# Two gated cross-attention blocks on one core: first key rows ahead of most query rows, and the pieces of all turns placed anew

## The chip, the cores and the metric

The kernel is one program on one core of a Trainium2 chip. The metric is the device time of one execution in microseconds, median of several runs; lower is better.

## What is computed

Two blocks, one after the other, on `x` of 16 batches x 256 tokens x 128 channels, with a context `ctx_512` of 16 x 1601 x 64. All weights are dense float32. Cut to what matters:

```
def layer0_attention(x, ctx):                 # 16 heads of 8 channels
    att  = softmax(causal(q(x) @ k(x).T) * scale) @ v(x)       # 256 x 256
    att += softmax((qc(x) @ kc(ctx).T) * scale) @ vc(ctx)      # 256 x 1601
    return att @ Wp + bp
def layer0_ffn(x):                            # 128 -> 512 -> 128, ternary weights
    h = bitlinear(x, norm1_w, w1)             # rmsnorm, 8-bit activations
    return bitlinear(act_scale * relu(h) ** 2 + act_bias, norm2_w, w2)
def layer1_attention(x, ctx):                 # softmax(q(x) @ k(ctx).T) @ v(ctx) @ Wo
def layer1_ffn(x):                            # router, top 2 of 8 experts, 128 -> 256 -> 128

x = x + tanh(g_xattn[0]) * layer0_attention(layernorm(x), ctx_512)
x = x + tanh(g_ffn[0])   * layer0_ffn(layernorm(x))
x = x + tanh(g_xattn[1]) * layer1_attention(layernorm(x), ctx_512)
x = x + tanh(g_ffn[1])   * layer1_ffn(layernorm(x))
```

## The kernel before

**Turns, phases, slots.** The work is a written-out timetable (`TIMETABLE`, built by `timetable` from tables). Turn i runs from -1 to 17. Phase 0 of a turn has 60 slots and holds the layer-0 attention of batch i; phase 1 has 52 slots and holds the layer-1 attention of batch i-1. A batch's heads go in four quads of four heads. In phase 0 a quad has 13 slots for the context keys (128 keys each) and two for its causal keys, in phase 1 it has 13. Everything else of the two blocks stands beside these slots: the layer-0 feed-forward of batch i and the keys, values and queries of batch i+1 in phase 1, the layer-1 keys and the experts of the batches before in phase 0.

**One slot on each engine.** TensorE computes the scores of the slot (`ST`, L1443), the first step of maxima (`MX`, L1411 against context keys, L1417 and L1423 causal), then the values of the slot before (`PV`, L1464), then the named pieces of the slot (most by L1392), then a second step of maxima if there is one. ScalarE takes the exponentials (`probs`, L1002) that the next slot's values need, and copies a finished quad's output (`yt`, L991), which a piece `Y<layer>.<quad>` on TensorE turns and VectorE divides. VectorE reduces the maxima (L1145, L1149).

**Maxima.** The scores' row maxima are found a quad ahead. For each job (a quad's context or causal part) VectorE reduces a step's `MX` to `mx`, then negates and turns the result (`nm`, `nT`, L1160 and L1173; piece `nT<layer>.<job>`). SyncE writes it to `max_rows` (L730) and, `MAX_IN_AFTER` = 2 slots later, reads it back as extra rows of `QX` or `QS` (L740), so that the score's matmul subtracts it. `maximum_steps` places the steps: it spreads them over the slots up to a deadline `LEAD` = 11 slots ahead of the quad so that each slot's steps and the VectorE load of the pieces there (`vector_load`) fill up to one level; a slot with heavy pieces gets one step less or none. A slot never takes more than two.

**Keys and queries.** Keys are computed by TensorE (`ctxT`, then `key<layer>.<chunk>`), split in two parts (`kpart`) by ScalarE and GpSimd, written by SyncE to `key_rows` in DRAM (`keys<layer>`, `send_keys`, L677) and read back by quad into `KX` (`keys<layer>.<quad>`, `send_quad`, L692) in the layout in which matmuls want them. Queries go the same way: `q0` to `q3` write `query_rows` (`send_queries`, L702), `Q0` to `Q3` read them (`take_queries`, L720): 0 is the cross query of layer 0 into `QX`, 1 and 2 the causal queries and keys into `QS` and `KS`, 3 the layer-1 query into `QX`. All of these are on SyncE's one queue in the order in which the timetable has them, and SyncE holds (a wait on a semaphore) in front of an issue whose source or target isn't ready.

**Tables.** `BESIDE` says in which slot of which phase each piece stands, `SEND_AT` in which slot SyncE's sends stand. Piece `nT` stands two slots after its job's last maximum step. Turns -1, 0, 1, 15, 16 and 17 differ (`moved_places`, `FIRST_ORDER`, `FIRST_SENDS`, `SHORT_FFN`, `LAYER1`, `LAST_ORDER`): at the start only batch 0's keys and queries exist, and phase 1 of turn 0 and phase 0 of turn 16 are merged into their neighbours, so that turn 1 starts with batch 1's causal part and does batch 0's feed-forward in its phase 0, and turn 15 takes the same in its phase 1. `loads` are the weights that SyncE loads ahead of everything else on its queue, behind the first context.

```
        for slot in range(SLOTS[phase]):
            for table, sends in ((BESIDE, False), (SEND_AT, True)):
                for name in table[phase].get(slot, []):
                    ...
                    if name[0:2] == "nT":
                        n = last_step[...] + 2
                    else:
                        n = index[moved[t.i, phase].get(key, (t.i, phase, slot))]
```

## Time and profile before

| | us |
|---|---|
| median of 3 runs | 3352.94 |
| lowest, highest | 3342.97, 3355.54 |
| the profiled execution's own time | 3351.54 |
| its span | 3349.8 |
| TensorE busy, share of the span | 3105.2, 93% |
| VectorE busy | 2753.4, 82% |
| ScalarE busy | 2511.7, 75% |
| GpSimd busy | 487.3, 15% |
| mean granted clock of TensorE | 0.978 |

The span is from the first instruction to the last; the execution's time has 1.7 us more around it. Busy times are sums over an engine's instructions, and the engines work beside each other. "Idle before" in a row is the time an engine stood still ahead of that instruction, with what released it; a granted clock of 1.00 is TensorE at 2.4 GHz. L-numbers are lines of the kernel before.

### The profile page before, as it was taken

Reading aid. Unit: us, or ns where it says so; the run is one execution under the profiler, and the core shown is the slowest. Engines: PE = TensorE matmul, PEld = TensorE weight load, DVE = VectorE, ACT = ScalarE, POOL = GpSimd, SP = SyncE. Lnnn points to the kernel's source line nnn. Section 1 sums busy time; section 2 is a strip of 40 time slices with the busy share of each in tenths; the row PEclk is TensorE's granted clock in tenths of the full one; section 3 lists DMA queues with packets and bytes.
Section 4 is the critical chain, followed back from the end, with each engine's and each line's share of the span. In section 5 each row is a group of like instructions: output and inputs, shape, how many; then the busy total and the mean of one; then the engine's idle time right before and its main releaser. Section 6 shows DMA issues by size and latency. Waiting matters only on the chain.

```text
span 3349.8 us, 112266 instructions
## 1 busy us (share of the span) xinstructions
PE 3105.2 (93%) x46028; PEld 1693.7 (51%) x46028; DVE 2753.4 (82%) x4879; ACT 2511.7 (75%) x5152; POOL 487.3 (15%) x981
## 2 busy tenths in 40 slices
PE   5878999999999999999999999999999999999887
PEld 2444554555545555554555545455554555555444
DVE  5667888888888888888888888888888888888784
ACT  2766877778787887778778787877877777787765
POOL 2111111111011111111111111111111111111100
PEclk6989999999999999999999999999999999999999
DMA  5413424323243431424333243431424333242210
GB/s 150 137 43 91 123 85 125 91 83 84 83 124 91 116 97 52 117 78 120 91 97 87 71 119 91 116 101 51 116 83 114 92 98 77 79 119 85 84 28 6
DMA packets 145009, 309.52 MB, mean 92 GB/s; under 512 B 39620, under 2 KB 94584, under 8 KB 144504
## 3 DMA queue, kind: packets, MB, share of 16 engines
q1 hardware_dynamic: 143352, 301.99, 32.3%
q8 instruction: 373, 6.11, 0.8%
q14 instruction: 132, 1.08, 0.1%
q10 hardware_dynamic: 1152, 0.33, 0.0%
HBM read 160.08 MB, written 142.15 MB: 90 GB/s over the span
## 4 chain that ended last, share of the span: by engine, by line
PE 64%; ACT 11%; DVE 9%; DMA 8%; issue 6%; SPq 1%; POOL 1%; DVEq 0%; POOLq 0%; ACTq 0%
PE PV L1464 19%; PE ST L1443 15%; PE MX L1411 12%; PE MX L1392 7%; ACT probs L1002 7%; PE ST L1392 7%; DVE mx L1145 5%; DMA key_rows<-kpart 4%; DMA KX<-key_rows 2%; DMA QX<-max_rows 1%; PE MX L1423 1%; PE MX L1417 1%; POOL probs L860 1%; ACT kpart L970 1%; DVE wide_b L1271 1%
## 5 line engine op out<-in xcount | busy, mean ns | idle before, releaser
L1002 ACT ACTIVATE probs<-ST 128x512 f32<-128x512 f32 (+2 forms) x3584 | 1917.4, 587 | 631.4 <-PE ST L1443 625.0
L1145 DVE TENSOR_REDUCE mx<-MX 128x2 f32<-128x804 f32 x2048 | 1953.5, 990 | 283.5 <-PE MX L1411 271.6
L1464 PE MATMUL PV<-probs,VX 128*9 128x256 f32 x13312 | 1045.3, 386 | 1.1 <-ACT probs L1002 0.6
L1411 PE MATMUL MX<-KX,QX 62*128 62x402 f32 x4096 | 846.3, 403 | 63.1 <-DVE mx L1145 27.2
L1443 PE MATMUL ST<-QX,KX 64*128 64x256 f32 (+1 forms) x6656 | 797.7, 315 | 103.2 <-ACT probs L1002 72.3
L1443 PEld LDWEIGHTS ST<-QX,KX 64*128 64x128 f32 (+1 forms) x6656 | 541.3, 184 | 517.0 <-ACT probs L1002 447.9
L1411 PEld LDWEIGHTS MX<-KX,QX 62*128 62x128 f32 x4096 | 404.6, 187 | 382.2 <-DVE mx L1145 156.9
L1464 PEld LDWEIGHTS PV<-probs,VX 128*9 128x9 f32 x13312 | 197.9, 88 | 314.6 <-issue 221.6
L848 POOL CAST npart<-nm 128x8 fp32r<-128x8 f32 x192 | 37.9, 197 | 1143.1 <-DVE nm L1160 906.9
L860 POOL TENSOR_SCALAR_AFFINE_SELECT probs<-probs 128x512 f32<-128x512 f32 x128 | 81.7, 639 | 643.6 <-ACT probs L1002 643.6
L829 POOL TENSOR_TENSOR kpart<-kpart 128x512 f32<-128x512 f32 (+1 forms) x128 | 133.3, 1041 | 281.1 <-ACT kpart L971 281.1
L1056 ACT ACTIVATE wide_a<-ST,bias_gu 128x256 f32<-128x256 f32 x248 | 104.1, 471 | 73.3 <-PE ST L1392 52.2
L1392 PE MATMUL MX<-xnT,up 128*32 128x256 f32 x2048 | 134.6, 380 | 3.7 <-DVE probs L1271 2.0
L1392 PE MATMUL MX<-down,wide_b 128*32 128x128 f32 x3968 | 134.5, 273 | 2.5 <-DVE wide_b L1271 0.9
L1392 PE MATMUL ST<-xnT,gate 128*32 128x256 f32 x2048 | 134.8, 381 | 0.0
L1149 DVE TENSOR_REDUCE mx<-MX 128x4 f32<-128x512 f32 x128 | 88.3, 690 | 50.4 <-PE MX L1423 49.7
L1286 DVE SCALAR_TENSOR_TENSOR acc<-MX,wts,acc 128x128 f32<-128x128 f32 x224 | 68.3, 346 | 73.0 <-PE MX L1392 73.0
L1392 PEld LDWEIGHTS MX<-down,wide_b 128*32 128x32 f32 x3968 | 110.3, 110 | 32.7 <-DVE mx L1145 11.0
L1271 DVE SCALAR_TENSOR_TENSOR wide_b<-MX,bias_gu,wide_a 128x256 f32<-128x256 f32 x248 | 108.6, 480 | 13.3 <-PE MX L1392 9.7
L1392 PE MATMUL ST<-ctxT,wck 65*32 65x512 f32 (+1 forms) x1024 | 111.8, 511 | 2.3 <-ACT bias_col L919 2.3
L1392 PE MATMUL ST<-wcv,ctxT 65*32 65x128 f32 (+1 forms) x3264 | 112.0, 273 | 0.3 <-issue 0.3
L1392 PEld LDWEIGHTS ST<-wcv,ctxT 65*32 65x32 f32 (+1 forms) x3264 | 92.1, 109 | 16.7 <-ACT kpart L971 2.5
(188 smaller groups left out, 2479.5 us busy)
## 6 DMA issues: line engine op xcount, KB each, us to landing
key_rows<-kpart SPq DMA_DIRECT2D x64, 1601.0 KB, 8.5
KX<-key_rows SPq DMA_DIRECT2D x256, 400.2 KB, 5.4
query_rows<-qpart SPq DMA_DIRECT2D x128, 256.0 KB, 2.3
QX<-query_rows SPq DMA_DIRECT2D x64, 256.0 KB, 4.4
ctx<-in_ctx SPq DMA_DIRECT2D x32, 384.0 KB
max_rows<-nT SPq DMA_DIRECT2D x768, 2.0 KB, 1.4
QS<-query_rows SPq DMA_DIRECT2D x32, 256.0 KB, 6.3
KS<-query_rows SPq DMA_DIRECT2D x32, 256.0 KB, 7.5
```

Of the source, the lines that this page charges most:

```text
L829: g.tensor_tensor(kpart[1][:, s], kpart[1][:, s], kpart[0][:, s], ALU.subtract).then_inc(kparts_ready, 1)
L860: g.affine_select(out=v, in_=v, pattern=[[0, HQ], [1, P]], compare_op=ALU.is_ge, fill=0.0, base=0, channel_multiplier=-1).then_inc(masked, 1)
L1002: a.activation(probs[0:rows, slot % P_RING, half * cols:(half + 1) * cols], act_bank(t, unit)[0:rows, 0:cols], ACT.Exp).then_inc(act_free, 1)
L1056: last = a.activation(gb[:, f, :], act_bank(t, name)[:, f * T:(f + 1) * T], ACT.Identity, bias=bias_gu[:, n:n + 1])
L1145: v.reduce_max(mx[:, k, first:first + QT * 4 + 1:QT * 4], banks[:, :, 0:MXW[n % 4]], AX_X).then_inc(dve_free, 1)
L1149: v.reduce_max(out, banks[:, :, 0:PARTS * P].rearrange("p b (r n) -> p b r n", r=PARTS), AX_X).then_inc(dve_free, 1)
L1271: s = v.scalar_tensor_tensor(out=hh[:, f, :], in0=dve_bank(t, name)[:, f * T:(f + 1) * T], scalar=bias_gu[:, n:n + 1], in1=tg[:, f, :], op ...
L1286: s = v.scalar_tensor_tensor(out=acc[:, q, :], in0=dve_bank(t, name)[:, q * C:(q + 1) * C], scalar=wts[:, q, e:e + 1], in1=src[:, q, :], o ...
L1392: last = t_.matmul(out[at:end, :], lhsT[:, at:end], rhs, start=start, stop=stop)
L1411: last = t_.matmul(banks[:, j * CHUNK:j * CHUNK + keys], max_operand(side, h, slice(q * P, (q + 1) * P)), max_operand(KX, h, slice(at, at ...
L1443: last = t_.matmul(banks[half][0:n, pair * (T - lo):(pair + 1) * (T - lo)], score_operand(keys, h, slice(tile * P, tile * P + n)), score_o ...
L1464: last = t_.matmul(PV[32 * j:32 * j + D + 1, lo:T], vals[0:n, tile, h, :], probs[0:n, k % P_RING, at * (T - lo):(at + 1) * (T - lo)], star ...
```

## The change

The tables are written anew. `BESIDE` and `SEND_AT` place many pieces one to four slots earlier or later. A table `MORE_LOAD` adds to (or takes from) the VectorE load that `maximum_steps` sees in 14 slots. `TURN_AFTER` puts `nT0.0` and `nT0.2` one slot after the last maximum step in place of two. `SHIFTED` moves pieces and sends of the turns at both ends by some slots. `FIRST_SENDS` puts `Q0` and `keys0.0`, the first query and key rows that are read back, ahead of `q2`, `Q1` and `Q2`. SyncE waits for the first context (`ctx_in`) ahead of `loads`, and ScalarE's `gate0` waits for VectorE's `up7` of the turn before.

```diff
--- before.py
+++ after.py
@@ -96,18 +96,18 @@
 
 
 BESIDE = [{
-    0: ["ctxT1.0", "ln2a", "Y1.3"], 1: ["ln2b"], 2: ["yT1"], 3: ["ctxT1.1"], 4: ["proj1"], 5: ["ln3a"], 6: ["xb1"],
-    8: ["xT1", "ln3b"], 10: ["xT2"], 12: ["qc1"], 13: ["val1.0", "router"], 14: ["route1"], 15: ["key1.0", "Y0.0"],
-    16: ["Y0.1", "val1.2"], 19: ["route2", "val1.1"], 20: ["route3", "key1.1"], 21: ["val1.3"], 22: ["key1.2"],
-    24: ["key1.3"], 28: ["gate0"], 29: ["up0"], 30: ["gate1"], 31: ["prT", "down0", "Y0.2"], 33: ["up1", "gate2"],
+    1: ["ln2a", "Y1.3"], 2: ["ln2b"], 3: ["yT1", "ctxT1.0"], 4: ["proj1", "ctxT1.1"], 6: ["xb1"], 7: ["ln3a"],
+    8: ["ln3b"], 10: ["xT2", "xT1"], 12: ["qc1"], 13: ["val1.0", "router"], 14: ["route1"], 15: ["key1.0", "Y0.0"],
+    16: ["Y0.1", "val1.2"], 18: ["route2", "val1.1"], 20: ["route3", "key1.1"], 21: ["val1.3"], 22: ["key1.2"],
+    24: ["key1.3"], 28: ["gate0"], 29: ["up0"], 30: ["gate1"], 31: ["prT", "down0"], 33: ["up1", "gate2", "Y0.2"],
     34: ["down1"], 35: ["Y0.3"], 39: ["up2"], 41: ["gate3"], 42: ["down2", "up3"], 43: ["gate4", "down3"],
-    44: ["Y0.4"], 45: ["up4"], 47: ["down4", "Y0.5"], 49: ["gate5"], 50: ["up5"], 51: ["gate6"], 52: ["down5"],
-    54: ["up6"], 56: ["gate7", "down6"], 57: ["up7"], 58: ["down7"], 59: ["downb", "Y0.6"]}, {
-    0: ["ctxT0.0", "ln0a", "Y0.7"], 2: ["ln0b"], 3: ["yT0", "ctxT0.1"], 4: ["xb0"], 5: ["proj0", "key0.0"],
+    44: ["Y0.4"], 45: ["up4"], 47: ["down4"], 48: ["Y0.5"], 50: ["gate5"], 51: ["up5"], 52: ["gate6", "down5"],
+    55: ["up6"], 56: ["gate7", "down6"], 57: ["up7"], 58: ["down7", "downb"], 59: ["Y0.6"]}, {
+    0: ["ctxT0.0", "ln0a", "Y0.7"], 1: ["ln0b"], 2: ["yT0", "ctxT0.1"], 3: ["key0.0", "xb0"], 5: ["proj0"],
     7: ["ln1a"], 8: ["key0.1"], 10: ["xT0", "ln1b", "rms0"], 11: ["qc0"], 12: ["q0"], 13: ["quant0", "key0.2"],
-    14: ["Y1.0", "k0"], 15: ["quant1"], 16: ["a1T"], 19: ["hid.0", "key0.3", "val0.0", "v0"], 21: ["hid.1"],
-    22: ["sq"], 23: ["val0.1"], 25: ["val0.3", "ssq", "val0.2"], 26: ["rms1"], 27: ["Y1.1"], 28: ["quant2"],
-    29: ["quant3", "quant4"], 31: ["quant5"], 33: ["quant6"], 35: ["a2T.0"], 38: ["a2T.1"], 42: ["ffn"], 47: ["Y1.2"]}]
+    14: ["Y1.0", "k0"], 15: ["quant1"], 16: ["a1T"], 19: ["hid.0", "key0.3", "val0.0", "v0", "hid.1"], 22: ["sq"],
+    23: ["val0.1"], 24: ["ssq"], 25: ["val0.2"], 26: ["rms1", "quant2", "quant3"], 27: ["Y1.1", "val0.3"],
+    28: ["quant4"], 30: ["quant5"], 33: ["quant6"], 34: ["a2T.0"], 36: ["a2T.1"], 42: ["ffn"], 49: ["Y1.2"]}]
 for _layer in range(2):
     for _job in JOBS[_layer]:
         _slot, _phase = _job.tile0 - TURN_AT, _layer
@@ -115,6 +115,11 @@
             _phase = 1 - _layer
             _slot += SLOTS[_phase]
         BESIDE[_phase].setdefault(_slot, []).insert(0, f"nT{_layer}.{_job.number}")
+
+
+MORE_LOAD = {
+    (0, 4): -1.0, (0, 18): 0.5, (0, 21): -0.5, (0, 25): 0.5, (0, 28): -0.5, (0, 41): -0.5, (0, 55): 0.5, (0, 56): 0.5,
+    (1, 7): -0.5, (1, 21): 0.5, (1, 32): 0.5, (1, 47): 0.5, (1, 50): 0.5, (1, 51): -1.0}
 
 
 def vector_load(phase, slot):
@@ -139,7 +144,7 @@
         deadline = SLOTS[0] * job.layer + job.tile0 - LEAD
         places = [((slot % turn) >= SLOTS[0], slot % turn - SLOTS[0] * ((slot % turn) >= SLOTS[0]))
                   for slot in range(before + 1, deadline + 1)]
-        loads = [vector_load(*place) for place in places]
+        loads = [vector_load(*place) + MORE_LOAD.get(place, 0.0) for place in places]
         level = 0.0
         while sum(max(0.0, level - load) for load in loads) < len(order):
             level += 0.01
@@ -159,11 +164,13 @@
 
 
 SEND_AT = [{
-    0: ["keys0.3"], 7: ["ctx0", "x"], 11: ["q3"], 13: ["Q3"], 26: ["keys1"], 28: ["keys1.0"], 30: ["keys1.1"],
-    44: ["keys1.2"], 59: ["keys1.3", "out"]}, {
-    5: ["ctx1"], 9: ["q0"], 11: ["q1"], 15: ["q2"], 19: ["keys0"], 20: ["Q0"], 21: ["keys0.0"], 24: ["Q1"],
+    1: ["keys0.3"], 7: ["ctx0", "x"], 11: ["q3"], 13: ["Q3"], 27: ["keys1"], 29: ["keys1.0"], 34: ["keys1.1"],
+    45: ["keys1.2"], 59: ["out", "keys1.3"]}, {
+    3: ["ctx1"], 9: ["q0"], 11: ["q1"], 15: ["q2"], 19: ["keys0"], 20: ["Q0"], 21: ["keys0.0"], 24: ["Q1"],
     25: ["Q2"], 28: ["keys0.1"], 40: ["keys0.2"]}]
 MAX_IN_AFTER = 2
+TURN_AFTER = {
+    "nT0.0": 1, "nT0.2": 1}
 
 
 SHORT_FFN = {"Y0.7": 1, "yT0": 2, "proj0": 3, "ln1a": 4, "ln1b": 6, "rms0": 6, "quant0": 8, "quant1": 9, "a1T": 11,
@@ -173,6 +180,21 @@
               "route3", "down0", "gate2", "up2", "prT", "down1", "gate3", "up3", "down2", "gate4", "up4", "down3", "gate5",
               "up5", "down4", "gate6", "up6", "down5", "gate7", "up7", "down6", "downb", "down7"]
 LAYER1 = {"ln2a": 27, "ln2b": 29, "xT1": 31, "qc1": 32, "q3": 33, "Q3": 35}
+
+
+SHIFTED = {
+    (NB, 0): {"downb": 3, "out": 1, "down7": 3, "ln3a": -1, "xb1": -1, "ln3b": -1, "router": 1, "route2": -1,
+             "key1.2": 2, "val1.1": 2, "val1.2": 2, "q3": -2, "val1.3": 1, "keys1": 3, "down2": -1, "xT2": -1,
+             "down0": -1, "key1.1": 3, "qc1": -1, "val1.0": -1, "keys1.0": 2},
+    (-1, 1): {"Q2": 3, "keys0.0": -2},
+    (1, 0): {"q3": -5, "Q3": -5, "qc1": -3, "xT1": -3, "ln2b": -2, "ln2a": -2},
+    (0, 1): {"a2T.0": -1, "keys0.0": 1, "v0": -4, "yT0": -1, "proj0": -2, "ln1b": 1, "rms0": 1, "hid.0": 1,
+             "hid.1": 1, "quant1": 1, "key0.0": 1, "key0.2": -2, "keys0": 1, "val0.0": 1, "q1": -1, "q2": -1,
+             "key0.1": -1, "key0.3": 1, "xT0": 1, "qc0": 1, "q0": 1, "k0": 1, "q0.": 1, "Y0.7": -2, "ln1a": -2,
+             "xb0": -2, "Q1": -2, "Q2": -2, "ln0b": 1, "quant5": 1, "a2T.1": -1, "ffn": -1},
+    (NB - 1, 1): {"a2T.0": 1, "quant6": 2, "ln1a": -1, "hid.0": 1, "a1T": 1, "quant2": -1},
+    (NB - -1, 0): {"route2": 1, "up1": 1, "route3": 1, "down0": 1, "gate2": -1, "up2": 1, "prT": 3, "down1": -1,
+             "down2": 1, "gate4": -1, "up4": 1, "down3": 1, "up5": 1, "gate3": -3}}
 
 
 def moved_places():
@@ -205,6 +227,10 @@
     move((16, 0), (16, 1), experts)
     move((LAST, 0), (LAST, 0), {name: n for n, name in enumerate(LAST_ORDER)})
     move((LAST, 0), (LAST, 0), {"keys1.3": 0, "out": len(LAST_ORDER)})
+    for turn, shifts in SHIFTED.items():
+        for name, by in shifts.items():
+            to = moved[turn][name]
+            moved[turn][name] = (*to[:2], max(0, to[2] + by))
     return moved
 
 
@@ -213,7 +239,7 @@
 LOADS_LATER = {"s_gate": 33, "s_up": 35, "s_downw": 38, "s_downb": 41}
 FIRST_ORDER = {"ctxT0.0": 0, "ln0a": 1, "ctxT0.1": 2, "ln0b": 4, "key0.0": 6, "key0.1": 7, "key0.2": 8, "key0.3": 9, "xT0": 11, "qc0": 12,
                "q0": 13, "k0": 14, "v0": 15, "val0.0": 17, "val0.1": 18, "val0.2": 19, "val0.3": 20, "xb0": 28}
-FIRST_SENDS = {"keys0": 10, "q0": 14, "q1": 15, "q2": 16, "Q0": 17, "Q1": 18, "Q2": 19, "keys0.0": 21}
+FIRST_SENDS = {"keys0": 10, "q0": 14, "q1": 15, "Q0": 16, "keys0.0": 17, "q2": 18, "Q1": 19, "Q2": 20}
 MERGED = ((0, 1), (16, 0))
 MAXIMA_FROM = {(0, 1): {0: (0, 0, 36), 1: (1, 0, 2), 2: (1, 0, 3)}, (16, 0): {0: (15, 1, 37), 1: (15, 1, 46)}}
 OUT_NAMES = ("Y1.3", "yT1", "proj1", "ln3a", "ln3b", "xT2", "router", "route1", "route2", "route3", "prT", "downb", "out")
@@ -343,7 +369,7 @@
                             continue
                         if name[0:2] == "nT":
                             layer = int(name[2])
-                            n = last_step[t.i + t.at(phase, layer), layer, int(name[4])] + 2
+                            n = last_step[t.i + t.at(phase, layer), layer, int(name[4])] + TURN_AFTER.get(name, 2)
                             n = max(n, index.get((t.i, phase, slot), 0))
                         else:
                             key = "q0." if sends and name == "q0" and (t.i, phase) in ((0, 1), (FIRST, 1)) else name
@@ -637,6 +663,7 @@
             for dst, src in context_loads:
                 sp.dma_start(dst, src).then_inc(loaded_first, 16)
             sp.dma_start(x0[:, :, :], x_v[0]).then_inc(x_in, 16)
+            sp.wait_ge(ctx_in, 32 + BASE)
             for dst, src in loads:
                 sp.dma_start(dst, src).then_inc(loaded, 16)
 
@@ -1050,6 +1077,8 @@
                         tg, gb, hh = expert_buffers(t, e)
                         if e >= buffers_back(t):
                             act.wait_ge(dve_free, t.dve(f"up{e - buffers_back(t)}"))
+                        elif e == 0 and t.has(f"up{NE - 1}", 1):
+                            act.wait_ge(dve_free, t.dve(f"up{NE - 1}", 1))
 
                         for f in range(FT):
                             n = e * FT + f
```

**SyncE's queue at the start.** The rows are DMA issues in the queue's order; `query_rows<-qpart` are writes of queries 0 and 1 (128x512) and 2 (128x2x256), `QX1`, `QS`, `KS` the reads of query 0, 1 and 2. Before:

```order
L677 DMA key_rows<-kpart0 128x2x1601
L677 DMA key_rows<-kpart1 128x2x1601
L702 DMA query_rows<-qpart 128x512 x4
L702 DMA query_rows<-qpart 128x2x256 x2
L720 DMA QX1<-query_rows 32x8x256 x2
L720 DMA QS<-query_rows 32x8x256 x2
L720 DMA KS<-query_rows 32x8x256 x2
L692 DMA KX<-key_rows 32x2x1601 x6
```

Now:

```order
L704 DMA key_rows<-kpart0 128x2x1601
L704 DMA key_rows<-kpart1 128x2x1601
L729 DMA query_rows<-qpart 128x512 x4
L719 DMA KX<-key_rows 32x2x1601 x2
L747 DMA QX1<-query_rows 32x8x256 x2
L729 DMA query_rows<-qpart 128x2x256 x2
L747 DMA QS<-query_rows 32x8x256 x2
L747 DMA KS<-query_rows 32x8x256 x2
L719 DMA KX<-key_rows 32x2x1601 x4
```

The first two reads of `KX` move from behind all twelve query transfers to behind the first four writes; the writes of query 2 and the reads of `QS` and `KS` now follow the read of query 0.

**SyncE's queue in turn 1, ahead of the first causal maxima.** Before:

```order
L730 DMA max_rows<-nT 16x32 x4
L740 DMA QS<-max_rows 2x2x256 x2
L692 DMA KX<-key_rows 32x2x1601 x2
L720 DMA QS<-query_rows 32x8x256 x2
L720 DMA KS<-query_rows 32x8x256 x2
```

Now:

```order
L757 DMA max_rows<-nT 16x32 x4
L767 DMA QS<-max_rows 2x2x256 x2
L747 DMA QS<-query_rows 32x8x256 x2
L747 DMA KS<-query_rows 32x8x256 x2
L719 DMA KX<-key_rows 32x2x1601 x2
```

The reads of `QS` and `KS` stand in front of the two reads of `KX` that used to precede them.

**SyncE's queue in turn 1, the layer-1 queries.** `query_rows` is written by `q3` and read by `Q3` into `QX1`. Before:

```order
L677 DMA key_rows<-kpart0 128x2x1601
L677 DMA key_rows<-kpart1 128x2x1601
L692 DMA KX<-key_rows 32x2x1601 x4
L702 DMA query_rows<-qpart 128x512 x2
L730 DMA max_rows<-nT 16x32 x4
L720 DMA QX1<-query_rows 32x8x256 x2
```

Now:

```order
L704 DMA key_rows<-kpart0 128x2x1601
L704 DMA key_rows<-kpart1 128x2x1601
L729 DMA query_rows<-qpart 128x512 x2
L719 DMA KX<-key_rows 32x2x1601 x2
L747 DMA QX1<-query_rows 32x8x256 x2
L719 DMA KX<-key_rows 32x2x1601 x2
```

The write and the read of query 3 come ahead of two `KX` reads and of the write and read of four maxima's rows.

**TensorE in phase 1 of a regular turn, from the values of slot 26 to those of slot 29 or 30.** `pick_y,yt` is `Y1.1`, `wcv,ctxT` is `val0.3`; each `ST<-QX,KX` opens the next slot, 28 being the first. Before:

```order
L1464 MATMUL PV<-probs,VX 9x256 x4
L1392 MATMUL MX<-pick_y,yt 32x36 x8
L1443 MATMUL ST<-QX,KX 128x256 x4
L1464 MATMUL PV<-probs,VX 9x256 x4
L1443 MATMUL ST<-QX,KX 128x256 x4
L1464 MATMUL PV<-probs,VX 9x256 x4
L1443 MATMUL ST<-QX,KX 128x256 x4
L1411 MATMUL MX<-KX,QX 128x402 x2
L1464 MATMUL PV<-probs,VX 9x256 x4
L1411 MATMUL MX<-KX,QX 128x402 x2
L1443 MATMUL ST<-QX,KX 128x256 x4
L1464 MATMUL PV<-probs,VX 9x256 x4
```

Now:

```order
L1493 MATMUL PV<-probs,VX 9x256 x4
L1421 MATMUL MX<-pick_y,yt 32x36 x8
L1421 MATMUL ST<-wcv,ctxT 32x128 x2
L1421 MATMUL ST<-wcv,ctxT 1x128
L1472 MATMUL ST<-QX,KX 128x256 x4
L1493 MATMUL PV<-probs,VX 9x256 x4
L1472 MATMUL ST<-QX,KX 128x256 x4
L1440 MATMUL MX<-KX,QX 128x402 x2
L1493 MATMUL PV<-probs,VX 9x256 x4
L1472 MATMUL ST<-QX,KX 128x256 x4
L1440 MATMUL MX<-KX,QX 128x402 x2
L1493 MATMUL PV<-probs,VX 9x256 x4
```

The first maxima (`MX<-KX,QX`) of the next batch's first quad of keys stand behind the score of slot 30 before, and behind the score of slot 29 now; `val0.3` now stands beside `Y1.1`.

## Rows read from the trace of the kernel before

**Rows 1.** The page: busy time by engine.
```profile
PE 3105.2 (93%) x46028; PEld 1693.7 (51%) x46028; DVE 2753.4 (82%) x4879; ACT 2511.7 (75%) x5152; POOL 487.3 (15%) x981
```

**Rows 2.** Windows: us, busy us (instructions) of PE, PEld, DVE, ACT, POOL, granted clock, DMA, GB/s.
```profile
0.00:50.00 50.00, 17.14 (x199) 9.99 (x199) 18.93 (x24) 14.15 (x37) 22.97 (x47) 0.82 0.71 203
1500.00:1700.00 200.00, 191.46 (x2881) 104.85 (x2876) 170.85 (x305) 156.32 (x322) 29.76 (x59) 0.99 0.34 95
```

**Rows 3.** Waits of PE, 300 to 3000 us: us, times, longest.
```profile
PE ST L1443 <- ACT probs L1002: 54.6, 204, 0.7
PE MX L1392 <- ACT yt L991: 10.6, 26, 0.5
PE MX L1411 <- DMA KX<-key_rows: 8.5, 10, 1.4
```

**Rows 4.** Timeline of PE, start: start, us, instruction, [idle before <-releaser].
```profile
41.24 0.31 PE L1527 MATMUL MX<-ident,bias_rows 32*128 32x32 f32 x1 [0.15 <-DVE t2T L1103]
48.49 1.04 PE L1411 MATMUL MX<-KX,QX 62*128 62x402 f32 x4 [6.94 <-DMA KX<-key_rows]
```

**Rows 5.** Chain of waits, start: start, us, what.
```profile
38.79 9.65 DMA KX<-key_rows
```

**Rows 6.** Timeline of SyncE's issues, start.
```profile
24.87 7.61 SPq L702 DMA_DIRECT2D query_rows<-qpart  x6
34.56 1.27 SPq L720 DMA_DIRECT2D QX<-query_rows  x2
```

**Rows 7.** Window at the start, columns as in rows 2.
```profile
37.40:48.40 11.00, 1.60 (x10) 1.13 (x10) 3.12 (x9) 0.00 (x0) 0.00 (x0) 0.50 1.11 227
```

**Rows 8.** Timeline of PE, turn 0.
```profile
131.65 0.51 PE L1443 MATMUL ST<-QX,KX 64*128 64x256 f32 x4 [1.40 <-DMA QX<-max_rows]
```

**Rows 9.** Timeline of PE, turn 1, first causal maxima.
```profile
189.29 0.62 PE L1417 MATMUL MX<-causal_half,ident_half 64*128 64x128 bf16 x8 [3.85 <-issue]
```

**Rows 10.** Timeline of SyncE's issues, turn 1.
```profile
177.78 0.79 SPq L692 DMA_DIRECT2D KX<-key_rows  x2
181.79 2.00 SPq L720 DMA_DIRECT2D QS<-query_rows  x2
```

**Rows 11.** Chain of waits, turn 1, ahead of the first layer-1 maximum.
```profile
268.43 6.46 issue
```

**Rows 12.** Timeline of SyncE's issues, turn 1, layer-1 queries.
```profile
264.11 0.82 SPq L702 DMA_DIRECT2D query_rows<-qpart  x2
...
270.23 0.81 SPq L720 DMA_DIRECT2D QX<-query_rows  x2
```

**Rows 13.** Timeline of PE, turn 1: score of slot 30, and qc1.
```profile
256.52 0.52 PE L1443 MATMUL ST<-QX,KX 64*128 64x256 f32 x4
...
261.75 0.61 PE L1392 MATMUL ST<-xnT,wq 128*32 128x256 f32 x8
```

**Rows 14.** Timeline of PE, turn 15, first layer-1 maximum.
```profile
3186.50 0.70 PE L1411 MATMUL MX<-KX,QX 62*128 62x402 f32 x2 [5.27 <-issue]
```

**Rows 15.** Timeline of SyncE's issues, turn 15.
```profile
3177.73 1.23 SPq L740 DMA_DIRECT2D QX<-max_rows  x2
3179.06 0.82 SPq L702 DMA_DIRECT2D query_rows<-qpart  x2
```

**Rows 16.** Timeline of PE, turn 7, first key maximum of the next batch.
```profile
1559.96 0.51 PE L1443 MATMUL ST<-QX,KX 64*128 64x256 f32 x4 [0.28 <-ACT probs L1002]
...
1561.27 0.50 PE L1443 MATMUL ST<-QX,KX 64*128 64x256 f32 x4 [0.25 <-ACT probs L1002]
1562.83 0.45 PE L1411 MATMUL MX<-KX,QX 62*128 62x402 f32 x2 [1.05 <-DMA KX<-key_rows]
...
1564.49 1.04 PE L1464 MATMUL PV<-probs,VX 128*9 128x256 f32 x8
```

**Rows 17.** Windows around that place in turns 3 and 7, columns as in rows 2.
```profile
760.00:768.00 8.00, 6.50 (x74) 2.70 (x67) 7.76 (x17) 6.06 (x12) 0.95 (x2) 1.00 1.10 227
1560.00:1568.00 8.00, 6.69 (x62) 2.85 (x66) 6.99 (x14) 4.65 (x9) 0.34 (x1) 0.79 1.10 221
```

## Prediction, made before the changed kernel was run

> **What bounds the kernel now.** I read the page first. TensorE is busy for 3105.2 us, 93% of the span of 3349.8 us [rows 1], so only its idle time, or its time at the lower clock, can be won back. The windows by stage say where that is [rows 2]: a regular 200 us holds 191.5 us of TensorE work, so 8.5 us are idle, while the first 50 us hold 17.1. The ends are thus much looser than the middle. The waits of the middle [rows 3] are mostly for ScalarE's exponentials (54.6 us in 204 pieces over 2700 us), then for ScalarE's copy of a quad's output (10.6), then for key rows (8.5, in 10 turns). The timelines of both ends then show single long stalls, taken one by one below.
>
> The sum is made against the profiled execution, 3351.5 us, which is 1.4 us under the median of the three runs. About 0.5% (16.8 us) is what a measurement can tell from no change.
>
> **The start: first key rows ahead.** TensorE's first maxima wait 6.94 us for KX and begin at 48.49 [rows 4]. The KX transfer that is waited for is issued at 38.79 and lands 9.65 us later [rows 5]. Ahead of KX, SyncE issues six writes of 256 KB and from 34.56 on six reads of 256 KB [rows 6]. In the changed order four of those writes and two of those reads are left in front of or beside the first two KX reads. Six transfers, 1.57 MB, are no longer there. At the 227 GB/s of the window in which they run [rows 7] they take 6.9 us. The floor is the setup, whose last TensorE piece ends at 41.55 [rows 4], so 6.9 us is the most. I take a little less, as the KX issue now waits for SyncE's turn behind two query writes: **-6.5** (ends -4.3 and -6.9; the low end if a read issued at 34.56 takes the 9.65 us of the slow one).
>
> The Trainium skill (DMA: Bandwidth & Descriptors, Anatomy of one DMA) has data move at 436 GB/s behind a fixed part. By that the 1.57 MB would be worth 3.6 us and the gain of this part 2.9 us less; the window of these very transfers shows half that rate.
>
> The new wait of SyncE for the first context ahead of `loads` holds back weights that are first used behind the keys. SyncE's last work on `loads` ends before its key issues, which come at about 23 us, just ahead of the 24.87 of [rows 6]. I cost it at nothing; if the context came late enough to delay the keys, each us would be one at the start.
>
> **Turn 0.** One score waits 1.40 us for its maximum row [rows 8]. Its DMA now goes out behind two KX issues, and in the changed order ahead of them. **-1.4** (ends 0 and -1.4).
>
> **Turn 1, QS and KS.** The first causal maxima wait 3.85 us [rows 9]. Two KX reads go out at 177.78, then QS at 181.79 and KS behind it, on one queue [rows 10]. The change sends QS and KS first and moves `v0` and `proj0` ahead of the stall. At 227 GB/s the 0.82 MB of KX take 3.6 us, but they started 4 us earlier, so only a part is in front. **-2.5** (ends 0 and -3.85).
>
> **Turn 1, the layer-1 queries.** TensorE waits 6.46 us from 268.43 on [rows 11]. The queries are written at 264.11 and read into QX at 270.23 [rows 12]. `qc1` runs at 261.75, in slot 32, and moves to the end of slot 29, which is at about 256.5, where the score of slot 30 starts [rows 13]: 5.2 us earlier. Written at about 258.9 and read at about 261.5, with two KX reads in front, QX lands at about 267, ahead of the need. **-5.5** (ends -3 and -6.46; less if the feed-forward ahead of `ln2a` is late).
>
> **Turn 15.** The same stall is 5.27 us [rows 14]. Here `query_rows` is written at 3179.06, right behind a maximum's read at 3177.73 that waited for its own write [rows 15]. The write now goes ahead of that read, and the read into QX follows it at about 3179.0, where it used to be one write (2.8 us) later: **-2.8** (ends -1 and -3.5).
>
> **Regular turns, gains.** `Y1.3` stands in the slot right behind its last values, and TensorE waits for the copy: 26 such waits make 10.6 us, 0.41 each [rows 3]. One of the two of a turn goes, as `Y1.3` moves one slot: 14 x 0.41 = **-5.7** (ends 0 and -6.3). A slot without a maximum makes TensorE wait for ScalarE, 0.25 us at 1561.27 [rows 16]. By the tables a turn has five such slots and then four: 14 x 0.25 = **-3.5** (ends 0 and -8; the steps that move by one slot elsewhere are in that end).
>
> **Regular turns, the price.** One move speaks against the change. `quant3` and `quant4` leave slot 29 of phase 1, so the planner puts the first key maximum of the next batch there, one slot earlier. The last piece of those keys (`key0.3`) stays where it is, and so do the sends. TensorE waits for KX there already: 1.05 us in turn 7 [rows 16], 10 waits of 8.5 us in all [rows 3]. A slot at this pace is 1.31 us (1559.96 to 1561.27). The moved `val0.3` gives back some 0.3 of it. So 10 turns lose about 1.0 each: **+10** (ends 0, if KX is there earlier than I see, and 14 x 1.31 = +18). Behind this wait are the values and scores of the slot, so ScalarE and VectorE stand too.
>
> The clock makes it dearer. In turn 3 the granted clock of the 8 us around this place was 1.00, in turn 7 it was 0.79 [rows 17], so part of that stretch ran at 1.2 instead of 2.4 GHz. The values at 1564.49 took 1.04 us there [rows 16]; at 1559.96 and 1561.27 a score and its values fit into 1.31 us. The low stretch, 0.21 of 8 us, is 1.7 us of clock lost, of which I take 1.1, as not all of it was needed. Some five turns that escape it now would not: **+5.5** (ends 0 and 14 x 1.7 = +24).
>
> The new wait of ScalarE at `gate0` is for work a turn old, and costs nothing. The reordered experts of the last turn and the rest of the repacking I can't price; I put 0, with ends of -8 and +8.
>
> Sum: -6.5 - 1.4 - 2.5 - 5.5 - 2.8 - 5.7 - 3.5 + 10 + 5.5 = -12.4, and 3351.5 - 12.4 = **3339 us**.
>
> **The rivals.**
> 1. *The repacking is worth more in every turn, and the key wait does not grow.* For it: 8.5 us are still idle in a regular stretch [rows 2], and half of that is small waits for ScalarE [rows 3], which a better spread of maxima attacks. Against it: the counts of slots hardly change. Without the +15.5, and with 7 us more of repacking: 3339 - 22.5 = 3316 us.
> 2. *The stalls at the ends only move.* The 18.7 us of the five terms there are given back in part at the next wait, as VectorE paces the first 16 maxima and one queue carries all rows. Half of it lost: 3339 + 9 = 3348 us.
> 3. *Slower: the key wait becomes a stall at half clock in every turn.* Place: the first maximum of KX in phase 1 of 14 turns. It decides from the point where each longer wait is followed by a low clock as in turn 7. Price: 14 x (1.31 + 1.7) = 42 us, against 28 us of gains: 3351.5 + 14 = 3366 us, and 3375 if the moved output and slots give nothing. For it: the two levels in [rows 17]. Against it: the mean wait now is 0.85 us, and many turns escape.
>
> The Trainium skill (TensorE: Matmul & The Clock Gate, HAM oscillation) tells of a loop that waits for a DMA in each pass and starts cold each time, paying the change of clock once per pass. By that rule rival 3 is the outcome; the trace agrees in turn 7 and not in turn 3.
>
> **How the numbers follow.** My forecast 0.50: the ends of its terms spread it over 3325 to 3353, so 0.22 is faster by over 0.5% (under 3336) and 0.28 within. Rival 1 0.22: 0.20 faster, 0.02 within. Rival 2 0.15: 0.14 within, 0.01 slower. Rival 3 0.13: 0.03 within, 0.10 slower (over 3370). Together faster 0.42, same 0.47, slower 0.11. The range leaves out the outer half of rival 1 and most of rival 3: 3312 to 3364.
>
> **What would show it.** The first maxima start near 42 instead of 48.49; the stalls of 3.85, 6.46 and 5.27 us are gone or under 3; the wait for `yt` is there once a turn; the wait for KX is 1.5 to 2.4 us in nearly every turn, with a granted clock under 0.85 around it. I am wrong if that wait is not longer, if the first maxima start after 45, or if 200 regular us hold over 193 or under 190 us of TensorE work.

## The result and the profile after

| | before | after |
|---|---|---|
| median (9 runs each), us | 3352.06 | 3326.38 |
| lowest, highest | 3342.97, 3355.54 | 3311.00, 3335.79 |
| profiled execution, us | 3351.54 | 3329.08 |
| its span, us | 3349.8 | 3327.2 |

The ratio of after to before is 0.9918, with a 95% interval of 0.9902 to 0.9934: the change takes 25.7 us off the median and 22.5 us off the profiled execution, where 12.4 was forecast. That is 0.8% faster, where the forecast (0.4%) lay within what it took for no change.

TensorE's work is the same [rows 1], so the gain is idle time. First row: the page's busy time of after; second: the window that answers to the second of [rows 2].

```profile
PE 3107.6 (93%) x46028; PEld 1707.4 (51%) x46028; DVE 2758.6 (83%) x4879; ACT 2503.1 (75%) x5152; POOL 479.7 (14%) x981
```

```profile
1500.00:1700.00 200.00, 191.10 (x2879) 105.37 (x2880) 171.77 (x305) 156.07 (x322) 29.04 (x59) 0.99 0.35 95
```

**Where the time went.** ScalarE's first exponentials of turns 0, 1, 2 and 15, from its timeline, mark the stages. Before:

```profile
75.62 0.60 ACT L1002 ACTIVATE probs<-ST 128x512 f32<-128x512 f32 x1 [44.60 <-PE ST L1443]
181.28 0.60 ACT L1002 ACTIVATE probs<-ST 128x512 f32<-128x512 f32 x1 [2.12 <-PE ST L1443]
395.82 0.60 ACT L1002 ACTIVATE probs<-ST 128x512 f32<-128x512 f32 x1 [0.29 <-PE ST L1443]
2999.82 0.60 ACT L1002 ACTIVATE probs<-ST 128x512 f32<-128x512 f32 x1 [0.30 <-PE ST L1443]
```

After:

```profile
68.44 0.60 ACT L1029 ACTIVATE probs<-ST 128x512 f32<-128x512 f32 x1 [36.31 <-PE ST L1472]
169.81 0.60 ACT L1029 ACTIVATE probs<-ST 128x512 f32<-128x512 f32 x1 [2.12 <-PE ST L1472]
374.63 0.60 ACT L1029 ACTIVATE probs<-ST 128x512 f32<-128x512 f32 x1 [0.31 <-PE ST L1472]
2986.34 0.60 ACT L1029 ACTIVATE probs<-ST 128x512 f32<-128x512 f32 x1 [0.31 <-PE ST L1472]
```

The start is 7.2 us shorter, turn 0 4.3, turn 1 9.7 (214.5 to 204.8), and turn 15 with the rest 9.1 (350.0 to 340.9). The 13 regular turns between are 7.7 us *longer* (2604.0 to 2611.7). All of the gain is at the ends, 30.3 us of it; the regular turns gave 7.7 back.

**The ends.** TensorE's timeline of after has, in order, the first key maxima, the score of turn 0 that waits for its maximum row, the first causal maxima of turn 1, the first layer-1 maxima of turn 1 and those of turn 15. They answer to [rows 4, 8, 9, 11, 14].

```profile
42.21 1.04 PE L1440 MATMUL MX<-KX,QX 62*128 62x402 f32 x4 [0.70 <-DMA QX<-query_rows]
...
121.67 0.51 PE L1472 MATMUL ST<-QX,KX 64*128 64x256 f32 x4 [0.82 <-DMA QX<-max_rows]
...
178.93 0.62 PE L1446 MATMUL MX<-causal_half,ident_half 64*128 64x128 bf16 x8 [1.60 <-issue]
...
254.18 0.45 PE L1440 MATMUL MX<-KX,QX 62*128 62x402 f32 x2 [1.86 <-issue]
...
3165.34 0.45 PE L1440 MATMUL MX<-KX,QX 62*128 62x402 f32 x2 [1.89 <-issue]
```

The waits of 6.94, 1.40, 3.85, 6.46 and 5.27 us are 0.70, 0.82, 1.60, 1.86 and 1.89 now: 17 us less in all.

**The regular turns.** TensorE's waits from 300 to 3000 us, the longest groups (total, times, longest), answer to [rows 3]:

```profile
PE ST L1472 <- ACT probs L1029: 47.1, 160, 0.4
PE MX L1440 <- DMA KX<-key_rows: 18.6, 12, 2.3
PE MX L1421 <- issue: 10.5, 4, 3.8
PE ST L1472 <- DMA QX<-max_rows: 4.5, 6, 1.4
PE MX L1446 <- issue: 3.4, 2, 3.2
PE MX L1421 <- DVE mx L1174: 3.0, 13, 0.2
...
PE MX L1440 <- DVE mx L1174: 2.4, 13, 0.2
```

Three lines of before, from the same view, that [rows 3] does not show:

```profile
PE ST L1443 <- DMA QX<-max_rows: 8.4, 9, 1.8
PE MX L1411 <- DVE mx L1145: 7.3, 39, 0.2
...
PE MX L1392 <- issue: 1.3, 1, 1.3
```

Three things show. The wait for key rows rose from 8.5 to 18.6 us, as forecast. Several small waits shrank: those for the exponentials by 7.5 us, those for maximum rows by 3.9, those of the maxima for VectorE by 4.9, and the name `yt` (10.6 us) is gone from the list. It is not gone as a wait: of the two `yt` waits of a turn, that of `Y1.3` (0.45 us) is gone, and that of `Y0.7` at the start of phase 1 fell from 0.35 to 0.23 and is now put down to VectorE's maxima, the group of 3.0 us in 13 times. `Y0.7` in turn 7, before and after:

```profile
1510.39 0.30 PE L1392 MATMUL MX<-pick_y,yt 128*32 128x36 f32 x13 [0.35 <-ACT yt L991]
```

```profile
1500.80 0.34 PE L1421 MATMUL MX<-pick_y,yt 128*32 128x36 f32 x16 [0.23 <-DVE mx L1174]
```

And there are waits whose releaser is "issue", of up to 3.8 us, where before has a single one of 1.3: TensorE stands though nothing that it waits for is late. They are in slots 34 and 35 of phase 0, in turns 2, 5, 6, 12 and 13. The first and the longest of them in TensorE's timeline:

```profile
440.76 0.29 PE L1446 MATMUL MX<-causal_half,ident_half 64*128 64x128 bf16 x2 [3.19 <-issue]
...
1245.99 0.43 PE L1421 MATMUL MX<-down,wide_b 128*32 128x128 f32 x2 [3.78 <-issue]
```

The DMA queues of after tell what is missing there. Packets, MB and share of the 16 engines, from 427.7 to 438.1 us, the 10 us that end in the stall:

```profile
q1 hardware_dynamic: 324, 1.67, 69.2%
q14 instruction: 1, 0.01, 0.4%
...
KX<-key_rows SPq DMA_DIRECT2D x4, 400.2 KB, 5.9
```

Queue 8 carries TensorE's instructions: the page has 373 packets of 16 KB on it, and the record has 95,458 instructions of TensorE (92,056 matmuls and weight loads, and its waits), 256 to a packet. In these 10.4 us it has no packet. The four reads of `KX` are issued from 429.67 on; the packet ahead of them began at 426.62, and the next at 438.12, as the last of their data moved. In turn 3, which has no stall, the same stretch (634.3 to 644.7) has two:

```profile
q1 hardware_dynamic: 316, 1.67, 68.4%
q8 instruction: 2, 0.03, 1.4%
```

One of these two began 0.38 us behind the issue of the first read, before its data moved (the first packet of `KX` starts 0.96 us behind the issue), the other 8.01 us behind it, near the end of the burst. So it goes in all turns from 2 to 14: in the five that stall, the first instruction packet behind the issue of the first read comes 7.5 to 8.5 us later; in seven others one comes within 1.3 us, and in turn 9 at 4.85.

So a theory, not in the prediction: **TensorE runs out of instructions, as its fetch comes late when it falls due while a burst of four `KX` reads runs.** The stall is dear because the clock falls: granted 1.00 from 427.7 to 438.1, and 0.67 from 438.1 to 444.

```profile
427.70:438.10 10.40, 9.56 (x182) 6.23 (x178) 7.28 (x15) 7.84 (x17) 0.40 (x2) 1.00 0.70 161
438.10:444.00 5.90, 3.23 (x46) 2.34 (x48) 1.24 (x4) 0.60 (x3) 0.00 (x0) 0.67 0.03 6
```

Worked out from the exponentials, as a mean over turns 2 to 14, slots 28 to 32 of phase 1 (the key wait) take 9.13 us where they took 8.01, and slots 34 to 36 of phase 0 take 6.54 where they took 4.81. That is 14.6 and 22.5 us; all other slots together are 29.4 us shorter.

### The profile page after: what moved, and what is told of

Read it like the earlier page. It is cut to its first block, busy times and chain, and to the rows that moved or that the text cites. A ratio compares the mean times of both kernels' runs of the same rounds, so it can differ in the third digit from the quotient of the medians.

```text
span 3327.2 us, 112293 instructions
## 1 busy us (share of the span) xinstructions
PE 3107.6 (93%) x46028; PEld 1707.4 (51%) x46028; DVE 2758.6 (83%) x4879; ACT 2503.1 (75%) x5152; POOL 479.7 (14%) x981
## 4 chain that ended last, share of the span: by engine, by line
PE 67%; ACT 9%; DVE 8%; DMA 8%; issue 5%; SPq 1%; POOL 1%; POOLq 0%; DVEq 0%; ACTq 0%
PE PV L1493 21%; PE ST L1472 17%; PE MX L1440 12%; PE ST L1421 7%; PE MX L1421 7%; ACT probs L1029 6%; DVE mx L1174 5%; DMA key_rows<-kpart 4%; DMA KX<-key_rows 2%; PE MX L1452 1%; PE MX L1446 1%; DVE wide_b L1300 1%; POOL probs L887 1%; ACT kpart L997 1%; SPq L757 1%
```

## The experiments

Medians in us; the kernel before ran on the same chip as its row. Kernels of different rows are compared by their ratios, 0.1% being 3.35 us.

| run | median | before | ratio, 95% |
|---|---|---|---|
| after | 3326.38 | 3352.06 | 0.9918, 0.9902 to 0.9934 |
| a1 late keys1.1 | 3302.25 | 3347.57 | 0.9860, 0.9843 to 0.9878 |
| a2 maximum in slot 30 | 3305.20 | 3347.57 | 0.9859, 0.9839 to 0.9880 |
| a3 maximum in slot 31 | 3297.81 | 3347.57 | 0.9844, 0.9827 to 0.9861 |
| a5 late keys1.1 and slot 31 | 3277.90 | 3350.22 | 0.9789, 0.9776 to 0.9801 |
| a4 before, late keys1.1 | 3348.46 | 3350.22 | 0.9984, 0.9975 to 0.9994 |
| b1 before, FIRST_SENDS | 3341.20 | 3347.57 | 0.9981, 0.9970 to 0.9991 |
| c2 before, regular tables | 3351.07 | 3350.22 | 1.0003, 0.9991 to 1.0015 |
| c1 after, no SHIFTED | 3344.22 | 3350.22 | 0.9982, 0.9969 to 0.9995 |
| c4 before, SHIFTED and FIRST_SENDS | 3318.44 | 3348.36 | 0.9910, 0.9895 to 0.9926 |
| d2 after, SHIFTED of the first turns alone | 3325.52 | 3348.36 | 0.9930, 0.9914 to 0.9945 |
| d1 after, stream moved by 16 KB | 3348.48 | 3348.36 | 0.9997, 0.9982 to 1.0011 |
| e1 after, stream moved by 8 KB | 3325.72 | 3352.73 | 0.9924, 0.9906 to 0.9942 |

### The burst and the key wait: a1, a2, a3, a5

```diff
--- after, a1
-    ... 29: ["keys1.0"], 34: ["keys1.1"],
+    ... 29: ["keys1.0"], 39: ["keys1.1"],
```

> Changed kernel, with the reads of layer-1 quad 1 (keys1.1) sent in slot 39 of phase 0 in place of 34. Theory (fetch): in five regular turns TensorE stands 1.6 to 3.8 us in slots 34 and 35, 13.7 us in all, as no 16 KB instruction fetch of TensorE is served while four KX reads of 400 KB run in one burst; with only two in the burst these waits fall under 3 us in all and slots 34 to 36 take 4.9 us again in place of 6.5: 3329 - 20 = about 3308 us in the profiled run, the median 10 to 24 us under the changed kernel's 3326. Rival (the stalls are of the work there, down1 and Y0.3, or chance): the waits stay at 10 us or more and the time within 3318 to 3334.

```diff
--- after, a2 (a3: 3.0 in place of 1.2)
-    (1, 7): -0.5, (1, 21): 0.5, (1, 32): 0.5, ...
+    (1, 7): -0.5, (1, 21): 0.5, (1, 29): 1.2, (1, 32): 0.5, ...
```

> Changed kernel, with the first key maximum of the next batch one slot later (slot 30, as in the kernel before). Theory (key wait): the wait for KX falls from 18.6 us in 12 turns to about 8.5 in 10, and slots 28 to 32 from 9.1 to 8.0 us: 14 x 1.1 = 15 us less than the changed kernel's 3326, about 3311. Rival (the wait only moves into the maxima that come later, VectorE being the bound): the KX wait falls, but the time stays within 5 us of 3326.

> Changed kernel, with the first key maximum two slots later (slot 31, two steps there). Theory (key wait): the keys are there, no KX wait over 0.3 us is left, slots 28 to 32 take 7.2 to 7.5 us: 14 x 1.7 = 24 us less than 3326, about 3302. Rival (VectorE is the bound in phase 1 and pays later): waits for maxima of 0.2 us or more grow by 5 us or more in all and the time stays over 3312.

The waits of a1, 300 to 3000 us:

```profile
PE MX L1440 <- DMA KX<-key_rows: 20.1, 13, 2.5
...
PE MX L1421 <- issue: 1.9, 2, 1.5
```

The issue waits fell from 13.9 us to 1.9, the ratio by 0.58% or 19 us, and the key wait stayed: the burst is the cause. One wait of 1.5 us is left, in turn 13. The same stretch of turn 2 (425.2 to 435.6 here) now has a fetch in it:

```profile
q1 hardware_dynamic: 166, 0.85, 35.1%
q8 instruction: 1, 0.02, 0.8%
```

The waits of a2 and then of a3, with the key wait nearly gone (a3 has none in its list) and the issue waits still there:

```profile
PE MX L1421 <- issue: 7.4, 3, 4.0
PE MX L1446 <- issue: 5.9, 3, 3.1
PE MX L1440 <- DVE mx L1174: 4.8, 26, 0.2
...
PE MX L1440 <- DMA KX<-key_rows: 1.7, 6, 0.4
```

```profile
PE ST L1472 <- ACT probs L1029: 55.5, 191, 0.4
PE MX L1421 <- issue: 6.0, 3, 3.0
PE MX L1446 <- issue: 5.4, 3, 2.6
PE MX L1440 <- DVE mx L1174: 4.6, 25, 0.2
```

One slot later is worth 0.59% or 20 us, two slots 0.74% or 25 us, against 15 and 24 expected. The key wait of a2 fell further than expected, to 1.7 us and not to 8.5. The waits of the maxima for VectorE grew by 2 us only, so the rival fails; in a3 those for the exponentials grew by 8 us, and the gain is what is left behind that. The first key maximum one slot earlier is thus one of the two costs of the change in its regular turns, the stalls of a1 the other.

> Changed kernel, with both: keys1.1 sent in slot 39 and the first key maximum in slot 31. Theory (two causes that add): the fetch stalls in slots 34 and 35 (11.4 us still there with slot 31 alone) and the KX wait (20.1 us still there with slot 39 alone) both go; a regular turn takes 197.0 to 197.6 us and the median is 3326 - 24 - 29 + a few = 3276 to 3285 us. Rival (one cause, the two edits only shift the instruction stream against the bursts): no better than the better of the two alone, 3294 to 3300.

Both edits together give 3277.90 us, 2.1% under before and 1.29% or 43 us under after. Alone they gave 19 and 25, so they add up. It is the fastest version here. Its waits are those of small, frequent kinds, and the longest row is ScalarE's exponentials:

```profile
PE ST L1472 <- ACT probs L1029: 54.8, 188, 0.4
PE ST L1472 <- DMA QX<-max_rows: 5.5, 5, 1.4
PE MX L1440 <- DVE mx L1174: 4.8, 26, 0.2
...
PE MX L1421 <- issue: 1.1, 2, 0.8
```

### Which kernel and which turns stall: a4, d1, e1

The same burst is in the kernel before, with one issue wait of 1.28 us in the 13 turns. In a4 it has `keys1.1` in slot 39 as well:

> Kernel before, with keys1.1 sent in slot 39 in place of 30. Theory (fetch): the kernel before has the same burst of four KX reads, but its instruction boundaries happen to fall so that only one turn of thirteen stalls (1.3 us); so splitting the burst gives at most 1 to 3 us: 3345 to 3348. Rival (the burst costs TensorE in other ways too, by slowing maxima rows or the next keys): 5 us or more, under 3342.

The medians differ by 1.8 us, the ratio by 0.16% or 5.4 us, with an interval of 2 to 8: between the theory's 1 to 3 and the rival's 5 or more, so this run does not decide what the burst costs the kernel before. The next two kernels put extra matmuls at the start, which change no later work.

```diff
--- after, d1 (e1: range(32))
+                    for _ in range(64):
+                        t_.matmul(MS[:, 0:2], ones[:, :], wabs[:, :], start=True, stop=True)
                     t_.matmul(MS[:, 0:2], ones[:, :], wabs[:, :], start=True, stop=True).then_inc(dve_full, 1)
```

> Changed kernel, with 64 more small matmuls (128x2 of ones by the weight sums, written to the place where the real one follows) at the start, which only put every later TensorE instruction further on in its stream: 64 matmuls with their weight loads are 8 KB of a 16 KB fetch. Theory (where the fetch boundaries fall against the burst of KX reads decides who stalls): the stalls of slots 34 and 35 leave turns 2, 6 and 13 and come to some of turns 3, 4, 7, 10, 11 and 14, whose last fetch ahead of the burst was served 6 us before slot 34 up to now. Rival (the stalls belong to those turns' data or clock): turns 2, 5, 6, 12 and 13 stall as before. The start is 3 to 6 us later; the time says little, 3320 to 3350.

d1 was mis-sized. Each call comes out as two matmuls and two weight loads (46156 matmuls in place of 46028), so the stream moved by one whole fetch:

```profile
q8 instruction: 374, 6.13, 0.8%
```

The boundaries stood where they had been in the work. Turns 5, 6 and 12 stalled again, and turn 9 as in a2, a3, c2 and d2; turns 2 and 13 were free. By itself it settles nothing, and turn 0 starts 26.5 us later. Half as many:

> Changed kernel, with 32 more of the small matmuls at the start in place of 64. (64 came out as 128 matmuls with 128 weight loads, 16 KB, one whole fetch: 374 fetches in place of 373 and every boundary where it had been; 32 are half a fetch.) Theory: now the boundaries fall half a fetch earlier in the work. The stalls of slots 34 and 35 leave turns 2, 6 and 9, and come to at least two of turns 3, 4, 7, 10, 11 and 14, which have had none in seven kernels with this stream. Rival (they belong to the turns): turns 5, 6, 9 and 12 stall as in all those kernels. The start is 13 us later.

All issue waits over 1 us of e1 in the regular turns:

```profile
656.87 0.34 PE L1421 MATMUL MX<-pick_y,yt 128*32 128x36 f32 x7 [1.75 <-issue]
...
2053.01 0.33 PE L1421 MATMUL MX<-pick_y,yt 128*32 128x36 f32 x3 [1.98 <-issue]
...
2853.53 0.38 PE L1493 MATMUL PV<-probs,VX 128*9 128x256 f32 x1 [1.28 <-issue]
```

These are turns 3, 10 and 14, and turns 2, 5, 6, 9, 12 and 13 have no such wait: the boundary decides which turns stall. And though turn 0 starts 12.9 us later (81.3), the median is that of after, 3325.72; in the trace turns 2 to 14 take 12.4 us less.

The traces say it more sharply. Number TensorE's recorded instructions from 0, matmuls, weight loads and waits together. Between 300 and 3000 us the 14 kernels of this document, before and after among them, have 41 issue waits of over 1 us, and in all 41 the instruction behind the wait is number 193 or 194 modulo 256, also in d1, which has 256 instructions more at the start, and in e1, which has 128. So all of them are at a boundary of the instruction packets. The issue waits ahead of the first causal and the first layer-1 maxima are not: in after they stand at 158, 235 and 149 modulo 256, and in e1 at 30, 107 and 21, 128 on. Those belong to the work, the others to the instruction stream.

They also show how the kernel before differs, which stalls once (turn 12, at the same instruction as after). Its stream is as long as that of after, so its boundaries are at the same counts. What differs is the time of the burst. TensorE passes the boundary ahead of the one at which after stalls, in turns 2, 6 and 13, 0.99, 0.18 and 0.99 us *ahead of* the issue of the first `KX` read in before, and 0.85, 0.15 and 0.22 us *behind* it in after; in before the packet that is due has come 0.52 us behind that issue at the latest. So the burst of after starts 0.3 to 1.8 us earlier against the stream in these turns. That this is the whole difference is argued and not shown, as no run moves the burst alone in the kernel before by so little.

### The ends and the tables apart: b1, c1, c2, c4, d2

b1 is before with the new `FIRST_SENDS`; c2 is before with the new `BESIDE`, `SEND_AT`, `MORE_LOAD`, `TURN_AFTER` and the wait at `gate0`; c4 is before with `FIRST_SENDS` and `SHIFTED`. The two that leave something out of after:

```diff
--- after, c1
-SHIFTED = { ... }
+SHIFTED = {}
--- after, d2
-    (NB, 0): {...}, (NB - 1, 1): {...}, (NB - -1, 0): {...}
```

> Kernel before, with the new FIRST_SENDS alone (first KX reads and query 0 ahead of query 2 and the reads of QS and KS). Theory: the first maxima start near 42 in place of 48.5 and turn 0 starts 7 us earlier, and all of it stays: 3352 - 7 = 3345 us. Rival (only moved): QS and KS, now behind, come late for the first causal maxima, and the time is within 2 us of 3352.

> Kernel before, with the new tables of the regular turns alone (BESIDE, SEND_AT, MORE_LOAD, TURN_AFTER and ScalarE's wait at gate0; the shifts of the end turns and FIRST_SENDS as before). Theory: the regular turns are no faster (2.3 us a turn from the repacking against 1.1 of KX wait and up to 1.7 of fetch stalls): 3347 + 8 = 3355, or 3340 where the fetch stalls fall elsewhere, with a KX wait of 18 us or more. Rival (the gain of the change is in the regular turns): 3335 or less.

> Changed kernel, with SHIFTED empty (the end turns stand as the moves of before have them). Theory: SHIFTED is worth 15 to 23 us of the 30 by which both ends became shorter (turn 0 4.3, turn 1 9.7, turn 15 and the last 9.1): 3326 + 19 = 3345 us, with the stalls ahead of the first layer-1 maxima in turns 1 and 15 back at 5 to 6 us each. Rival (the ends gain from FIRST_SENDS and the tables alone): within 5 us of 3326.

> Kernel before, with the ends' changes alone (SHIFTED and FIRST_SENDS; the tables of the regular turns as before). Theory (ends and regular turns add up, and the regular tables were worth nothing): 3350 - 6 - 18 = 3326 us, as the whole change. The first maxima start near 42, turn 1 takes 205 to 208 us. Rival (the shifts fit only the new tables): over 3335.

> Changed kernel, with the shifts of the first turns kept and those of turns 15 to 17 taken out. Theory: both ends have their own share of the 18 us that SHIFTED was worth; the end turns gave 9.1 us by the two traces, 2 of them by the tables: 3326 + 7 = 3333 us, with the stall ahead of the first layer-1 maxima of turn 15 back at 3 to 5 us and turn 1 at 205 us. Rival (only the first turns count, the last ones are bound by VectorE): within 3 us of 3326.

`FIRST_SENDS` alone is worth 6.4 us, and nothing is given back. The regular tables alone are worth nothing (1.0003), with a key wait of 19.9 us and issue waits of 12.6. The ends alone are worth 0.90%, as much as the whole change. `SHIFTED` is the difference of c1 and after, 0.64% or 21 us. In c1 the first causal maxima of turn 1 and the first layer-1 maxima of turns 1 and 15 wait again:

```profile
186.08 0.26 PE L1434 MATMUL MX<-causal_half,ident_half 64*128 64x128 bf16 x1 [6.49 <-issue]
...
268.71 0.70 PE L1428 MATMUL MX<-KX,QX 62*128 62x402 f32 x2 [6.63 <-issue]
...
3181.05 0.70 PE L1428 MATMUL MX<-KX,QX 62*128 62x402 f32 x2 [3.25 <-issue]
```

The causal wait of c1 is longer than before (6.49 against 3.85). It is 3.95 in b1 and 4.42 in c2, so neither `FIRST_SENDS` nor the tables alone make it so, and why both together do is open; the shift takes it to 1.60. d2 is less clear. In its trace the last turns take 347.3 us against 340.9 and the wait of turn 15 is 3.43, so the shifts of the last turns give 6.4 us there, near the 7 expected; by the ratios they give 0.12%, 4 us, inside the intervals, which do not exclude nothing. Their size stays open.

## Why the prediction was right, and where it was not

- **The start, -6.5.** Right: the first maxima begin 6.3 us earlier, turn 0 7.2, b1 gives 6.4. The rate of the window, 227 GB/s, was the one to take. The 436 GB/s of the Trainium skill (DMA: Bandwidth & Descriptors, Anatomy of one DMA) are stated there for transfers that GpSimd issues, and these are SyncE's; by them the start would have given 3.6 us.
- **The wait ahead of `loads`, nothing.** Right: c1, with it, starts turn 0 at 70.1, b1, without it, at 70.2.
- **Turn 1, -2.5 and -5.5; turn 15, -2.8.** The waits fell by 2.25, 4.60 and 3.38 us, close to the terms. Half of it lost at the next wait (rival 2) did not come.
- **The ends as a whole, -18.7.** Too small: 30.3. Turn 0 gave 4.3, not 1.4 (its row wait only fell by 0.6), and the last turns 5.7 beside the wait. I had priced single long stalls and put the other shifts at nothing. Of what they gave beside, the traces show, over turns 0, 1 and 15 to 17, waits for VectorE's maxima that fell by 4.7 us and waits for GpSimd's masks that fell by 2.1; the rest is not itemised.
- **`Y1.3`, -5.7.** Right: 13 waits of 0.45 us are gone and one `yt` wait a turn stayed, as forecast. That it shrank by 0.12 us is 1.6 more.
- **The slots without maxima, -3.5.** Too small: the waits for the exponentials fell by 7.5.
- **The key wait, +10, and its clock, +5.5.** Right in size: the wait rose by 10.1, the two terms made 15.5, slots 28 to 32 took 14.6 more, and a2 gives 20 back. TensorE's time at the lower clock in slots 26 to 44 of phase 1, summed over turns 2 to 14, rose from 40.0 to 51.2 us, by my estimate 5.6 us of work at half the clock. It was not as even as I said: the waits are 1.0 to 2.3 us in 12 turns, and the granted clock of the 8 us around them is under 0.85 in 7 of the 12.
- **"The rest of the repacking at 0".** This is the step that failed, twice. All other slots of the regular turns gave 29.4 us where my two terms had 9.2, so the first half of rival 1 was right, and its second, that the key wait would not grow, was wrong. And slots 34 to 36 took 22.5 us more for 13.7 us of fetch stalls, which no term or rival had. These two misses and the key wait nearly cancel, and the regular turns came out at +7.7 where the sum had +6.3. That agreement is luck, and of this pair of traces only: turns 2 to 14 take 2604.0 us in before, 2592.9, 2594.2 and 2596.2 in b1, a4 and c4 with the same tables, and 2605.9 to 2614.8 in the four traces with the new ones (after, c1, c2, d2), 13 us more in the mean.
- **Rival 3, half clock in every turn,** did not come: 14.6 us and not 42.
- **The number.** The profiled execution is 10 us under the 3339: the ends were 11.6 us better than the sum and the regular turns 1.4 worse. I gave 0.47 to a time within 0.5% of before and 0.42 to a faster one; it was the latter.

On the clock, the stall of 3.19 us above cost more than itself, as the granted clock was 0.67 from 438.1 to 444, and so did the key waits. The Trainium skill (TensorE: Matmul & The Clock Gate, HAM oscillation) has a loop pay the change of clock at each DMA wait. The traces agree in part: in after the turns 4, 8, 9 and 14 have a key wait of 1.0 to 1.7 us and no time at the lower clock, and the other nine turns have some. a5 shows the other side: TensorE's time at the lower clock over turns 2 to 14 is 13.6 us, against 75.0 in after and 40.8 in before.

The Trainium skill (Runtime: NRT & Kernel Launch, Instruction fetch mechanics) has instructions come in blocks of 16 KB, 256 instructions, while the engine executes, at a cost mostly hidden. The traces agree on the size and, for the kernel before with its one wait of 1.28 us, on the cost; in after the cost was 22.5 us.

## What to carry to other kernels

A wait named "issue" of one to four us, that comes back in the same turns with different instructions behind it, is worth a look at the instruction queue. Count the engine's instructions up to each such wait: if the counts agree modulo the instructions of a packet, here 256, they are fetch stalls. If a long burst of other transfers ends just there, split the burst, which here took one number in a table and gave 19 us. When work is packed anew, find for each moved consumer whether its producer moved with it; here the first key maximum went one slot ahead of keys that did not, and two slots back gave 25 us. And a schedule that is no faster can hide two losses and one gain of the same size, so take regular stages apart slot by slot before calling them unchanged.

## What the runs showed of the hardware

- When an instruction packet of TensorE fell due just behind the issue of four 400 KB reads on SyncE's queue, it came 7.5 to 8.5 us behind that issue, and TensorE stood 1.6 to 3.8 us (five turns of after). With two reads in the burst 12 of 13 turns had no such wait, and one had 1.5 us (a1).
- All 41 such waits of over 1 us in 14 traces are at instruction 193 or 194 modulo 256 of TensorE's record.
- The Trainium skill (DMA: Bandwidth & Descriptors, Arbitration in Queues, rings and completion order) has each DMA engine go round its queues packet by packet. By that a fetch that stands in its queue would not wait for a whole burst. In the five turns it came when the burst was nearly through; in turn 9 one came in its middle, at 4.85 us. Whether the late ones stood in the queue or were asked for late, the traces don't show.
- Whether a burst stalls TensorE depends on where a 16 KB boundary falls: 8 KB of instructions at the start moved the stalls from turns 2, 5, 6, 12 and 13 to turns 3, 10 and 14, and 16 KB left those of turns 5, 6 and 12 in place.
